# Rotary embedding of Q and K: six operations on one engine, or four and two on two engines

**Profile.** The page is one execution under the profiler, slowest core; times in us unless marked ns, Lnnn a source line. Parts: engine busy times, 40 slices in busy tenths (PEclk is TensorE's granted clock), DMA queues, the critical chain, the costliest instruction groups (busy, mean ns, idle before and its releaser), DMA issues.

```text
span 2168.5 us, 37366 instructions; the slowest of 8 cores (2156.3 to 2168.5 us)
## 1 busy us (share of the span) xinstructions
PE 2054.3 (95%) x10223; PEld 1029.9 (47%) x10370; DVE 1753.2 (81%) x2015; ACT 1029.5 (47%) x1554; POOL 1132.4 (52%) x660
## 2 busy tenths in 40 slices
PE   3898998999999999999999999999999999999998
PEld 3446645656564444444444444444444444444443
DVE  6776677485567999989879999898798569999996
ACT  4366233232335555555555555555542035666663
POOL 4665166171515555555555555555544326666665
PEclk9999999999999999999999999999999999999999
DMA  7766657475653554634243332333238652454544
GB/s 210 149 148 151 120 132 159 115 163 140 163 178 129 137 161 133 166 127 133 94 149 115 112 125 104 112 121 98 103 134 270 187 185 79 146 176 165 176 155 194
DMA packets 137061, 315.08 MB, mean 145 GB/s; under 512 B 14112, under 2 KB 79776, under 8 KB 125344
## 3 DMA queue, kind: packets, MB, share of 16 engines
q1 hardware_dynamic: 122656, 279.12, 38.6%
q0 software_dynamic: 14208, 33.56, 10.3%
HBM read 270.69 MB, written 83.89 MB: 164 GB/s over the span
## 4 chain that ended last, share of the span: by engine, by line
PE 75%; DVE 12%; issue 6%; DMA 4%; ACT 1%; POOL 1%; DVEq 0%; SPq 0%; ACTq 0%; POOLq 0%
PE bank L885 28%; PE bank L1005 17%; PE bank L799 8%; PE bank L805 8%; PE bank L957 4%; PE bank L905 4%; PE bank L926 3%; DMA xt<-xb 2%; DMA xs<-xtp 1%; PE bank L752 1%; DVE bank L1323 1%; DVE wsum L1350 1%; PE bank L913 1%; DVE bank L1204 1%; DVE hop L1370 1%
## 5 line engine op out<-in xcount | busy, mean ns | idle before, releaser
L885 PE MATMUL bank<-X,wsum 128*128 128x512 f16 x2048 | 495.5, 379 | 8.9 <-ACT cb L1696 6.3
L1680 ACT ACTIVATE ebig<-bank,biasc 128x512 bf16<-128x512 f32 x512 | 337.4, 688 | 328.4 <-PE bank L905 321.5
L1005 PE MATMUL bank<-hb,dw 128*128 128x512 bf16 x1756 | 387.0, 380 | 5.0 <-DVE out_acc L1495 2.9
L885 PE MATMUL bank<-X,raw 128*128 128x512 f16 x1536 | 373.9, 379 | 9.4 <-DVE cb L1361 3.5
L805 PE MATMUL bank<-X,ws 128*128 128x512 f16 x1344 | 306.4, 387 | 22.2 <-DVE ot L1176 19.1
L885 PEld LDWEIGHTS bank<-X,wsum 128*128 128x128 f16 x2048 | 199.9, 98 | 256.3 <-issue 21.0
L1900 POOL TENSOR_TENSOR tsum<-tsum,ebig 128x2048 f32<-128x2048 f32 x64 | 270.0, 4218 | 82.1 <-ACT ebig L1680 82.1
L1005 PEld LDWEIGHTS bank<-hb,dw 128*128 128x128 f16 x1792 | 175.4, 98 | 216.7 <-issue 7.3
L885 PEld LDWEIGHTS bank<-X,raw 128*128 128x128 f16 x1536 | 149.4, 98 | 196.0 <-issue 21.0
L805 PEld LDWEIGHTS bank<-X,ws 128*128 128x128 f16 x1344 | 132.3, 99 | 179.4 <-issue 32.8
L1495 DVE SCALAR_TENSOR_TENSOR out_acc<-bank,dsc_sb,out_acc 128x512 f32<-128x512 f32 x256 | 177.9, 744 | 33.2 <-PE bank L1005 28.9
(11 more groups left out here) (134 smaller groups left out, 3013.2 us busy)
## 6 DMA issues: line engine op xcount, KB each, us to landing
raw<-guq SPq DMA_DIRECT2D x64, 1024.0 KB, 5.4
dw<-dwq SPq DMA_DIRECT2D x64, 512.0 KB, 4.5
hops<-hop SPq DMA_DIRECT2D x32, 896.0 KB, 3.8
hb<-hops SPq DMA_DIRECT2D x56, 512.0 KB, 6.5
ws<-wip POOLq DMA_DIRECT2D x96, 256.0 KB, 8.2
xt<-xb SPq DMA_DIRECT2D x16, 1024.0 KB, 14.2
vd<-ot SPq DMA_DIRECT2D x64, 128.0 KB, 3.8
xs<-xtp SPq DMA_DIRECT2D x32, 256.0 KB, 5.3
```

Of the source, the lines that this page charges most:

```text
L885: mm = e.matmul((two if k in (2, 7, 4) else one)[:, :], src[:, o + c * 128:o + c * 128 + 128], self.xop[XOP[k]][:, c * 512:c * 512 + 512], ...
L1005: mm = e.matmul((two if k in (2, 7, 4) else one)[:, :], self.dw[m % 8][:, o + c * 128:o + c * 128 + 128], self.hb[r % 2][k][:, c * 512:c * ...
L1680: e.activation(self.ebig[:, kb * 512:kb * 512 + 512], self.psc[n % 2][:, :], AF.Exp, bias=self.biasc[:, c:c + 1], scale=SCALE).then_inc(se ...
```

**Starting point.**

| | before |
|---|---|
| median of 3 runs | 2181.69 us (2176.16 to 2376.04) |
| the profiled execution | 2170.11 us |
| its span, slowest core | 2168.5 us |
| TensorE busy | 2054.3 us, 95% |
| VectorE busy | 1753.2 us, 81% |
| ScalarE busy | 1029.5 us, 47% |
| GpSimd busy | 1132.4 us, 52% |

**Task.**

```python
# X: (4, 2048, 2048), 16 heads of 128
xn = layernorm(X)
Q, K, V = split(layernorm(xn) @ W_in)        # heads of 128
def rope(x):                                 # on the first 64 channels of each head
    xr, xp = x[..., :64], x[..., 64:]
    x1, x2 = xr[..., 0::2], xr[..., 1::2]
    xr = xr * cos + interleave(-x2, x1) * sin
    return concat(xr, xp)
ctx = softmax(rope(Q) @ rope(K).T / sqrt(128)) @ V
attn = ctx @ W_out + xn
ffn = (silu(xn @ Wg.T) * (xn @ Wu.T)) @ Wd.T   # dequantised 8-bit weights
out = X + attn + ffn
```

**Modification.** VectorE computes the two cosine products into `ra` as well, and GpSimd's `turn_pool` is gone. VectorE's order within a turn becomes: both products of `one`, both products of `two`, subtraction, addition. The tiles, their types and the placing of the turns in VectorE's order stay as they were.

```diff
-COS_AT = {"Q": ((0, 11), (1, 2)), "K": ((0, 11), (0, 13), (1, 1), (1, 4))}
@@ def turn_vector
         if rests:
             e.wait_ge(self.s_xb, rests)
             e.wait_ge(self.s_xa, rests)
+        e.wait_ge(self.s_e if half else self.s_c11, 2 * s + g + 1)
+        e.tensor_mul(self.prs[:, :], one[:, :], self.sin[:, o:o + 512]).then_inc(self.s_rs, 1)
+        e.tensor_mul(self.ra[0][:, :], one[:, :], self.cos[:, o:o + 512]).then_inc(self.s_ra, 1)
         e.wait_ge(self.s_c22 if half else self.s_c21, 2 * s + g + 1)
         e.tensor_mul(self.rs[:, :], two[:, :], self.sin[:, o:o + 512]).then_inc(self.s_rs, 1)
-        e.wait_ge(self.s_e if half else self.s_c11, 2 * s + g + 1)
-        e.tensor_mul(self.prs[:, :], one[:, :], self.sin[:, o:o + 512]).then_inc(self.s_rs, 1)
+        e.tensor_mul(self.ra[1][:, :], two[:, :], self.cos[:, o:o + 512]).then_inc(self.s_ra, 1)
         e.wait_ge(self.s_rs, 2 * n + 2)
         e.wait_ge(self.s_ra, 2 * n + 2)
         e.tensor_sub(one[:, :], self.ra[0][:, :], self.rs[:, :]).then_inc(self.s_ro, 1)
@@ def proj_pool
-        for r, j in turns_at(COS_AT, s, x):
-            self.turn_pool(e, r, j)
@@
-    def turn_pool(self, e, s, j):
-        half, g = TURNS[s][j]
-        n, o = TI[s] + j, 1024 * blk(s, g) + 512 * half
-        one, two = (self.part_tile(s, t, g) for t in HALF_TILES[half])
-        if n == 0:
-            e.wait_ge(self.s_const[1], 32)
-        else:
-            e.wait_ge(self.s_ro, 2 * n)
-        if (s, j) == (6, 1):
-            e.wait_ge(self.s_const[3], 32)
-        e.wait_ge(self.s_e if half else self.s_c11, 2 * s + g + 1)
-        e.tensor_mul(self.ra[0][:, :], one[:, :], self.cos[:, o:o + 512]).then_inc(self.s_ra, 1)
-        e.wait_ge(self.s_c22 if half else self.s_c21, 2 * s + g + 1)
-        e.tensor_mul(self.ra[1][:, :], two[:, :], self.cos[:, o:o + 512]).then_inc(self.s_ra, 1)
```

**Predicted.** TensorE bounds the projections, except around turns, where it waits for VectorE. Perhaps a third to half of 19 us saved on VectorE is on the path, 6 to 9 us: from 2176 and 2182 us to 2172 us, range 2156 to 2194.

**Effect.** The edit cost 0.92% of the run time.

The kernel became slower: 1.0092 times the time before, 95% interval 1.0056 to 1.0127. That is about 20 us: the executions that are compared took 2167.78 to 2181.69 us before and 2193.08 to 2198.10 us after. (The medians over all eight executions of each, 2278.86 and 2246.42 us, mix in executions in which one die ran at a lower clock; they are left out of the ratio.) The forecast was 2172 us, within 2156 to 2194.

The account below looks back on a forecast made before the run.

Parts of the forecast that it names:

- TensorE waits on VectorE, so what counts is the length of a turn: Projection stage, around the turns: TensorE waits 19.1 us for VectorE's evictions and 13.3 us for the maxima, both behind a rotation.
- Six operations at about 680 ns, 4080 ns a turn, 0.8 us less: VectorE's turn in the projections: six operations take 4080 ns instead of 4892 ns for four; 19 us over 24 turns.
- GpSimd still runs squares, weight sums and transfer issues beside the turns, and those will disturb some of the six: Projection turns: GpSimd loses 64 us of work, but what it still runs slows some of VectorE's six operations; no size given.
- The idle time before the subtraction is small: VectorE's turn: idle time ahead of the first subtraction is 8.3 us in 24 turns, some of which would be saved.
- Nothing behind the projections changes: After the projection stage: work stays as it was, so an earlier end there moves the kernel's end by the same amount.
- The strongest way to the other side: VectorE's turns: sine products stay slow, cosine products add 34 to 58 us, half to all reaching TensorE's waits; some 2210 us.

**Why the prediction was wrong.**

**The outcome and its main cause.** The kernel became 0.92% slower (0.56 to 1.27%), about 20 us, where 2172 us, a gain of 6 to 9 us, was forecast. The main cause is that GpSimd's order of work lost the cosine products that had paced it. What stands behind them, weight loads and weight sums, moved forward by up to most of a step, and both hold up VectorE, the loads by way of a tile that it waits for. Of the 18.4 us that the mean core lost, 9.7 lie in steps 6, 12 and 16 (29.29, 28.00 and 24.62 us instead of 24.07), where weight loads now run beside the transfers of `xs`, a piece of the residual that VectorE reads between its evictions: its stores in step 6 landed after 7.6 us instead of 2.1 (median, core 0). With GpSimd's loads made to wait for the first turn, which puts them about where they had been, these steps took 24.07 us again; and in the kernel before, with its cosine products untouched, weight loads issued early made them 26.93, 26.80 and 24.97 us and the kernel 1.0041 times as long (1.0012 to 1.0070). Another 4.8 us lie in the steps that hold the third turn (7, 9, 13, 17), 3.5 of them in step 7, where GpSimd's weight sums now meet that turn and stretch it to 9.06 us. With the sums made to wait for the turns, step 7 took 27.10 us instead of 31.06 and the kernel 1.0020 times the time before (0.9985 to 1.0054). The clock added about as much again as the waits: in steps 6 to 19, which lost 14.9 us, TensorE waited 7.3 us longer, and it was at half of its clock for 25.2 us instead of 7.3. In step 6 the six cores whose clock fell around the end of the wait lost 1.5 to 3.2 us more than they had waited, the other two 0.2 us.

**"TensorE waits on VectorE, so what counts is the length of a turn."** Half right. TensorE does wait on VectorE, and more than before: 36.2 us instead of 19.1 for the evictions. But VectorE's queue also holds waits, and the largest of the new time stands behind one of those, the tile `xs`: 57.6 us on core 0, 16.7 us on the same core before. In step 6 it reached TensorE by way of ScalarE, which waits for VectorE's work on `xs` (TensorE's wait there: 1.1 to 4.2 us, none before). The length of a turn has no part in it.

**"Six operations at about 680 ns, 4080 ns a turn, 0.8 us less."** The size was right for a turn that nothing disturbs: 3.88 to 3.89 us from the first start to the last end, in seven of the eight first and second turns of the K steps (4.2 in the eighth). The step from there to the mean was wrong. The means of the six operations add up to 6245 ns, and over the eight cores the 24 turns take 141.0 us from first start to last end instead of 124.2. The forecast took the excess of the sine products (1724 and 1268 ns against 677) to be the cosine products' doing and so to go away with them. Part of it was (1.65 us for a sine product beside a cosine product, 0.69 alone), and those two did shorten; but an operation with two inputs in SBUF takes up to 2.6 us when it begins beside a weight sum of GpSimd, and the change raised the number of such operations in a turn from three to five. Weight sums are longer than cosine products too (2.3 us against 1.2 to 1.4), so to trade one for the other is no gain. When the sums were made to wait, the 24 turns took 111.8 us, against 124.2 us before: with the sums out of the way a turn is 0.5 us shorter, of the 0.8 us that were forecast.

**"GpSimd still runs squares, weight sums and transfer issues beside the turns, and those will disturb some of the six."** This is the step that failed. It named the right work but left it where it had been. The turns' waits went out of GpSimd's order together with the products, and the forecast counted only the 64 us of products. The weight loads for step 8 went out 4.8 us into step 6 instead of 3.2 us into step 7, and the weight sums of step 7 began 5.6 us earlier, on VectorE's third turn. The sum of the forecast has no term for either, and none for the clock, though the profile before had 0.94 and 0.96 in two stretches with turns.

**"The idle time before the subtraction is small."** Right, and it fell from 8.3 to 2.5 us. TensorE's wait for the maxima fell too, from 15.2 to 3.9 us in the mean of the cores. These are the gains that were looked for, and they are smaller than what came with them: the wait for VectorE's evictions rose from 15.9 to 29.8 us.

**"Nothing behind the projections changes."** Right: 1543.14 us before and 1544.39 after from the end of the projections to the end of the core.

**The strongest way to the other side** was that VectorE's two more operations would come on top, to some 2210 us. The sign was right and the reason wrong: with GpSimd's loads and sums both held back behind steps 6, 8, 12 and 16, all six operations stayed on VectorE and steps 6 to 19 took 364.9 us, less than the 389.6 us of the changed kernel and less than the 374.7 us before.

**What stays open.** Step 2 is 2.7 us longer after the change and was not isolated. The two runs that held only the loads back took 1.0079 and 1.0080 times the time before, where at most 1.006 was expected; their gain of 7 to 8 us is seen in the steps alone, taken outside the stretches of 0.81 of the clock and compared with the changed kernel's profile of another time. So for the whole time the loads' share rests on the run that issued them early. Over the whole kernel TensorE was at half of its clock for 64.3 us per core instead of 39.4, and for 23.4 us with GpSimd's loads and sums both held back. An estimate from this: 24.9 us more at half clock cost at most 12.5 us of the 18.4, and less where TensorE stood idle anyway. No run changed the clock alone.

**What to carry to other kernels.**

When work is taken off an engine, ask what stands behind it in that engine's order and what held it there: a wait that goes away with the work lets out loads and sums that nobody meant to move. A prefetch that has no time to win can still cost time, if it takes bandwidth from a transfer that someone waits for; look at the time from issue to landing of the others. And between VectorE and GpSimd count not the operations but the operations with two SBUF inputs that have a GpSimd operation beside them, and place the long GpSimd operations away from them.

**What the runs showed of the hardware.**

A VectorE product of 128 x 512 with both inputs in SBUF takes 0.68 us alone and up to 2.6 us when a GpSimd sum of 2.1 to 2.6 us has begun ahead of it; an addition with one input in a bank stays at 0.68 us. GpSimd is slowed as well: its subtraction of two weight tiles takes 2.57 us beside the turn and 2.12 us without it.

Four weight loads of 256 KB, started by GpSimd, raised the median landing time of SyncE's 256 KB stores in step 6 from 2.1 to 7.6 us (core 0); with those loads held back it was 2.1 us again. The Trainium skill, page "DMA: Bandwidth & Descriptors", section "Issuing engines are not separate DMA queues", says that transfers started by different engines run on the same 16 DMA engines and interleave. The trace agrees: GpSimd's queue took 23.2% of the 16 engines in that step, and SyncE's packets took 59.6% of 28 us (16.7 us) for 2.71 MB instead of 48.4% of 24 us (11.6 us) for 2.56 MB.

TensorE's clock fell to half (1.2 instead of 2.4 GHz) around the end of its waits, but not always: in step 6 after a wait of 3.0 to 4.2 us it fell on six cores, for 3.4 or 6.8 us, and after one of 3.9 us on core 0 it did not.

In the profiles of the six experiments most cores were granted 0.81 of the clock for a stretch of the projection stage, in five of them of about 160 us; in the two profiles before them none was. A step that takes 24.07 us at full clock takes 29.3 us in it. In the kernel whose GpSimd waited but computed nothing these stretches went on for much of the projections and cost more than what was to be measured.
